# Batch 0's projections, parts and stack transfers of the first attention, and its clears, placed inside the LoRA stage ahead of it

## The diff under test

`attention` takes a function `first`, and calls it with a set of its own pieces before it opens its block; `lora_ffn` takes them as `ahead` and runs them inside its block. `f2` and `at1` are joined in this way; the second attention and the first LoRA stage keep their order. The attention's tiles are now allocated while those of the LoRA stage are live. The hidden layer's products leave PSUM bank 7 (`MISC`) alone from group 1 on and rotate over five banks instead of six.

```diff
 def lora_ffn(nc, m, name, prefetch=None, ahead=None):
-        hidden_banks = (4, 5, 6, 7, 2, 3)
+        rotated = (2, 3, 4, 5, 6) if ahead else (2, 3, 4, 5, 6, 7)
+        hidden_banks = [4, 5, 6, 7] + [rotated[n % len(rotated)] for n in range(FT * (GROUPS - 1))]
...
+            if ahead:
+                @block.sync
+                def _(sp):
+                    ahead.sp_first(sp)
...
             @block.gpsimd
+                if ahead:
+                    pool.wait_ge(k["dt"], 1)
+                    ahead.pool_clear(pool)
                 for g in range(GROUPS - 1):
                     group_power(nc, pool, m, g, k["stats"], k["power"])
+                    if ahead and g == 1:
+                        ahead.pool_parts(pool, 0)
...
             @block.tensor
+                    if ahead and g == 2:
+                        pe.wait_ge(k["h"], FT)
+                        ahead.pe_turn(pe)
+                    if ahead and g == 3:
+                        ahead.pe_k(pe, 0)
                     if g:
                         second(pe, g - 1)
+                    if ahead and g == 2:
+                        ahead.pe_q(pe, 0)
                 second(pe, GROUPS - 1)
...
             @block.scalar
+                    if ahead and g == 2:
+                        ahead.act_copy(act)
...
             @block.vector
                     residual_stats(nc, dve, m, g, k["stats"], k["x"], g + 1)
+                    if ahead and g == 0:
+                        dve.wait_ge(k["power"], 1)
+                        ahead.dve_norm(dve, 0)
+                    if ahead and g == 1:
+                        ahead.dve_evacuate(dve, 0)
+                        ahead.dve_parts(dve, 0)
+                        dve.wait_ge(k["power"], 2)
+                        ahead.dve_norm(dve, 1)
...
 def attention(nc, m, name, dram, a, rope, first=None):
+        def pool_clear(pool):
+            for r in range(STACKS):
+                clear_stack(r)
+            nc.gpsimd.memset(zero[:], 0.0).then_inc(k["zero"], 1)
+            clear_values(pool)
+
+        def sp_first(sp):
+            sp_puts(sp, 0)
+            sp_gets(sp, 0)
...
             @block.sync
-                puts(0)
-                gets(0)
+                if not first:
+                    puts(0)
+                    gets(0)
                 puts(1)
                 gets(1)
...
             @block.tensor
+                if first:
+                    pe_q(pe, 1)
+                    turn_group(nc, pe, m, 1, 1, k["xn"], k["xtp"])
+                    pe_k(pe, 1)
...
             @block.vector
+                if first:
+                    dve_evacuate(dve, 1)
+                for g in range(2 if first else 0, GROUPS):
                     normed_group(nc, dve, m, g, k["lp"], k["xn"])
+                if first:
+                    dve_parts(dve, 1)
...
             @block.gpsimd
                 last_power(nc, m, k["lp"])
+                if first:
+                    pool_parts(pool, 1)
...
-        lora_ffn(nc, m, "f2")
-
-        attention(nc, m, "at1", dram, m.w.a1, True)
+        attention(nc, m, "at1", dram, m.w.a1, True, first=lambda ahead: lora_ffn(nc, m, "f2", ahead=ahead))
```

More of the change, by code:

```diff
@@ L776, in _, with lora_ffn @@
                             ln(q + 1)
-def lora_ffn(nc, m, name, prefetch=None):
+def lora_ffn(nc, m, name, prefetch=None, ahead=None):
     w = m.w
@@ L799, in lora_ffn, with used_until @@
         DOWN, LOG, LOG_TOK, HOT = 0, 1, 2, 3
-        hidden_banks = (4, 5, 6, 7, 2, 3)
-        HB_N = len(hidden_banks)
+        rotated = (2, 3, 4, 5, 6) if ahead else (2, 3, 4, 5, 6, 7)
+        hidden_banks = [4, 5, 6, 7] + [rotated[n % len(rotated)] for n in range(FT * (GROUPS - 1))]
+        def used_until(n):
+            return max((i + 1 for i in range(n) if hidden_banks[i] == hidden_banks[n]), default=0)
         with nc.Block() as block:
@@ L817, in _ @@
                                         .to_broadcast([P, TILES, DIM]), ALU.add).then_inc(k["order"], 1)
+                if ahead:
+                    pool.wait_ge(k["dt"], 1)
+                    ahead.pool_clear(pool)
                 for g in range(GROUPS - 1):
                     group_power(nc, pool, m, g, k["stats"], k["power"])
+                    if ahead and g == 1:
+                        ahead.pool_parts(pool, 0)
             def up(g, f):
-                bank = hidden_banks[(g * FT + f) % HB_N]
+                bank = hidden_banks[g * FT + f]
                 nc.tensor.matmul(ps[:, bank, :], w.wi[:, f * P:(f + 1) * P], m.xt[:, 2 * g:2 * g + 2, PAD:],
@@ L831, in lora @@
             def lora(g, f):
-                bank, rows = hidden_banks[(g * FT + f) % HB_N], slice(f * ER, (f + 1) * ER)
+                bank, rows = hidden_banks[g * FT + f], slice(f * ER, (f + 1) * ER)
                 nc.tensor.matmul(ps[:, bank, :], w.lora_b[rows, f, f * P:(f + 1) * P], down_rows[rows, g, :], start=False,
@@ L880, in _ @@
                 for g in range(GROUPS):
+                    if g == 1:
+                        pe.wait_ge(k["dr"], GROUPS)
                     for f in range(FT):
@@ L883, in _ @@
                         if g:
[L884 to L889, removed]
+                            if used_until(n):
+                                pe.wait_ge(k["h"], used_until(n))
                             up(g, f)
@@ L914, in _ @@
                             act.wait_ge(k["o"], g - 1)
-                        nc.scalar.activation(h[:, g % 2, f, :], ps[:, hidden_banks[n % HB_N], :], ACT.Relu,
+                        nc.scalar.activation(h[:, g % 2, f, :], ps[:, hidden_banks[n], :], ACT.Relu,
                                              bias=w.wi_b[:, f:f + 1]).then_inc(k["h"], 1)
+                    if ahead and g == 2:
+                        ahead.act_copy(act)
             @block.vector
@@ L1128, in allowed_pairs, with attention @@
     return (chunk[None, :] <= chunk[:, None]) | (pos[None, :] <= pos[:, None] + LOOKAHEAD)
-def attention(nc, m, name, dram, a, rope):
+def attention(nc, m, name, dram, a, rope, first=None):
     JS, GS = 4, HEADS // 4
@@ L1317, in pe_out, with sp_puts @@
             ins.then_inc(k["out"], 1)
+        def sp_puts(sp, b):
+            if b >= 2:
+                sp.wait_ge(got[(b - 2) % STACKS], GOT * ((b - 2) // STACKS + 1))
+            for ready in (k["p0"], k["p1"], k["p2"]):
+                sp.wait_ge(ready, b + 1)
+            sp.dma_start(q_dram[b % 2].rearrange("c d h t -> (d h) c t"), parts[:, b % 2, 0]).then_inc(put[b % 2], 16)
+            for c in range(PARTS):
+                sp.dma_start(k_dram[b % 2, :, c].rearrange("a d h t -> (d h) a t"), parts[:, b % 2, 1])\
+                    .then_inc(put[b % 2], 16)
@@ new lines, in sp_gets @@
+        def sp_gets(sp, b):
+            r, part = b % STACKS, PARTS * HD
+            sp.wait_ge(put[b % 2], PUT * (b // 2 + 1))
+            if b < STACKS:
+                sp.wait_ge(k["clear"], 2 * (r + 1))
+            else:
+                sp.wait_ge(k["st"], KT * JS * (b - STACKS + 1))
+            for c in range(PARTS):
+                sp.dma_start(q_stack[c * part:(c + 1) * part, r, :, :].rearrange("p h t -> p (h t)"),
+                             q_dram[b % 2].rearrange("c d h t -> (c d) (h t)")).then_inc(got[r], 16)
+            sp.dma_start(k_stack[0:STACK, r, :, :].rearrange("p h t -> p (h t)"),
+                         k_dram[b % 2].rearrange("a c d h t -> (a c d) (h t)")).then_inc(got[r], 16)
@@ new lines, in dve_evacuate @@
+        def dve_evacuate(dve, b):
+            for n, (done, evacuated) in enumerate(((k["qp"], k["qe"]), (k["kp"], k["ke"]))):
+                dve.wait_ge(done, b + 1)
+                if rope:
+                    nc.vector.tensor_tensor(raw[:, b, n, :], misc, a.turns, ALU.mult).then_inc(evacuated, 1)
+                else:
+                    shift = a.bq[:, 0:1] if n == 0 else 0.0
+                    ins = nc.vector.tensor_scalar(parts[:, b, n, 0, :], misc[:, 0:SEQ], shift, None, ALU.add)
+                    if n:
+                        ins.then_inc(k["p0"], 1)
+                    nc.vector.tensor_scalar(qk[:, b, n, :], misc[:, 0:SEQ], shift, None, ALU.add)\
+                        .then_inc(evacuated, 1)
@@ new lines, in dve_parts @@
+        def dve_parts(dve, b):
+            dve.wait_ge(k["qe"], b + 1)
+            dve.wait_ge(k["ke"], b + 1)
+            if rope:
+                nc.vector.tensor_tensor(parts[:, b, :, 0, :], raw[:, b, :, 0:SEQ], raw[:, b, :, SEQ:], ALU.add)\
+                    .then_inc(k["p0"], 1)
+                dve.wait_ge(k["full"], b + 1)
+            dve.wait_ge(k["p0"], b + 1)
+            nc.vector.tensor_tensor(parts[:, b, :, 1, :], qk[:, 0 if rope else b], parts[:, b, :, 0, :], ALU.subtract)\
+                .then_inc(k["p1"], 1)
+            dve.wait_ge(k["p1"], b + 1)
+            dve.wait_ge(k["rest"], b + 1)
+            nc.vector.tensor_tensor(parts[:, b, :, 2, :], qk_rest[:], parts[:, b, :, 1, :], ALU.subtract)\
```

(78 more changed lines are left out.)

## The computation

```python
x = x + _L0_attn_a_ref(_layernorm(x), ...)      # state space
x = x + _L0_ffn_ref(_layernorm(x), ...)         # LoRA feed-forward
x = x + _L0_attn_b_ref(_layernorm(x), ...)      # long convolution
x = x + _L0_ffn_ref(_layernorm(x), ...)         # LoRA feed-forward, "f2"
x = x + _L1_attn_a_ref(_layernorm(x), ...)      # attention, 16 heads of 8, "at1"
...
def _L0_ffn_ref(x, ...):
    top1 = argmax(softmax(x @ gate_W.T + gate_b))
    base = x @ wi_W.T + wi_b
    for i in range(8):
        inter = relu(base + (x @ lora_A[i].T) @ lora_B[i].T)
        out += (top1 == i)[..., None] * (inter @ wo_W.T + wo_b)
def _L1_attn_a_ref(x, ...):
    q, k, v = heads(x @ w_qkv.T)
    q, k = rope(q), rope(k)
    return (softmax(q k^T / sqrt(8)) v) @ w_out.T + b_out
```

## Where the time went without the edit

| | us |
|---|---|
| median of 3 runs | 1197.46 |
| lowest, highest | 1189.33, 1203.91 |
| profiled execution, its own time | 1201.1 |
| span of the profile | 1199.8 |

### Its profile

One profiled execution on the slowest core, in us unless ns is written; L12 is line 12 of the kernel. 1 busy time (PEld: TensorE's weight loads), 2 busy tenths in 40 slices (PEclk: granted clock), 3 DMA queues, 4 the chain that ended last, 5 costly groups with the idle time before them and its releaser, 6 DMA issues. The chain is left out here.

```text
span 1199.8 us, 17874 instructions
## 1 busy us (share of the span) xinstructions
PE 908.1 (76%) x6006; PEld 560.7 (47%) x6006; DVE 775.8 (65%) x1640; ACT 519.2 (43%) x1014; POOL 531.2 (44%) x419
## 2 busy tenths in 40 slices
PE   3788888687982975888887939944689897884993
PEld 1233343233651453455444639822456564463981
DVE  6699999996248356677747763454566664776335
ACT  1787767431322310555566732221244444772220
POOL 3498979893043138445002136756131200212672
PEclk9898999898996986899998989975799999897997
DMA  6531414105500006233303011213523410001122
GB/s 228 186 117 70 143 44 143 44 1 135 146 2 1 1 1 181 73 106 91 85 2 141 1 42 43 49 42 96 130 68 95 107 42 2 1 2 44 41 47 78
DMA packets 69952, 86.02 MB, mean 72 GB/s; under 512 B 5696, under 2 KB 57896, under 8 KB 67176
## 3 DMA queue, kind: packets, MB, share of 16 engines
q1 hardware_dynamic: 66920, 78.84, 22.5%
q0 software_dynamic: 2944, 6.04, 2.0%
HBM read 65.30 MB, written 19.14 MB: 70 GB/s over the span
## 5 line engine op out<-in xcount | busy, mean ns | idle before, releaser
L1439 DVE TENSOR_REDUCE at_max<-psum 128x4 f32<-128x1024 f32 (+1 forms) x128 | 147.0, 1162 | 104.4 <-PE psum L1252 104.3
L1544 ACT ACTIVATE at_e<-psum 128x1024 f32<-128x1024 f32 (+1 forms) x128 | 122.7, 959 | 111.1 <-PE psum L1279 110.3
L456 POOL TENSOR_TENSOR h_state<-h_state,c_rows 128x1024 f32<-128x1024 f32 x64 | 151.4, 2385 | 19.9 <-DVE h_state L539 18.9
L288 POOL TENSOR_TENSOR ln_rstd<-ln_var_eps,minus_half 128x4 f32<-128x4 f32 x37 | 39.0, 1056 | 242.1 <-DVE ln_var_eps L281 242.1
L539 DVE TENSOR_TENSOR_SCAN h_state<-psum,h_state 128x1024 f32<-128x1024 f32 x64 | 144.4, 2282 | 2.3 <-ACT psum L734 0.9
L598 PE MATMUL psum<-h_state,ident 128*128 128x512 f32 x256 | 123.9, 614 | 1.6 <-POOL h_state L456 1.5
L734 ACT ACTIVATE psum<-delta,pack_early 128x510 f32<-128x510 f32 x128 | 82.4, 679 | 56.1 <-DVE h_state L539 55.9
L1279 PE MATMUL psum<-at_q_stack,at_k_stack 128*128 128x256 bf16 (+1 forms) x512 | 81.3, 271 | 9.1 <-DVE at_max L1439 7.4
L1252 PE MATMUL psum<-at_k_stack,at_q_stack 96*128 96x256 bf16 (+1 forms) x512 | 84.1, 283 | 4.7 <-DMA at_k_stack<-at_k_parts 4.7
L2192 ACT ACTIVATE ex_h_t<-psum 128x512 f32<-128x512 f32 x46 | 27.5, 597 | 127.5 <-PE psum L2109 127.5
L1293 PE MATMUL psum<-at_e,at_v 128*32 128x256 f32 (+1 forms) x1024 | 78.4, 380 | 0.4 <-ACT at_v L1559 0.3
(11 more groups left out here) (314 smaller groups left out, 2040.2 us busy)
## 6 DMA issues: line engine op xcount, KB each, us to landing
c_rows<-bc_rows_scratch SPq DMA_DIRECT2D x32, 512.0 KB, 3.7
at_k_parts<-at_qk_parts SPq DMA_DIRECT2D x48, 192.0 KB, 7.0
at_q_stack<-at_q_parts SPq DMA_DIRECT2D x48, 192.0 KB
at_k_stack<-at_k_parts SPq DMA_DIRECT2D x16, 576.0 KB
toeplitz<-kernel_scratch SPq DMA_DIRECT2D x8, 1024.0 KB, 11.1
b_rows<-bc_rows_scratch SPq DMA_DIRECT2D x20, 256.0 KB, 5.1
e_w<-in_m_w_dram SPq DMA_DIRECT2D x2, 2048.0 KB, 10.1
at_q_parts<-at_qk_parts SPq DMA_DIRECT2D x16, 192.0 KB, 3.9
```

The lines of the kernel that those rows point to most:

```text
L456: nc.gpsimd.tensor_tensor(h, h, cs[:, n:n + 1, :].to_broadcast([P, CH, BANK]), ALU.mult)\
L1439: nc.vector.tensor_reduce(mx[:, i, GS * j:GS * j + GS], slot_heads(("sq", s, i))[:, :, 0:key_end[i]], AX.X, ALU.max).then_inc(k["mx"], 1)
L1544: nc.scalar.activation(e[:, s % 2, i, :, lo:], slot_heads(unit)[:, :, lo:], ACT.Exp, scale=SCALE).then_inc(k["ex"], 1)
```

## Expected

A chain of latencies, not busy engines, was taken to bound the kernel, with GpSimd pacing SyncE's queue. Attention coming 11.4 us earlier, the 4.4 lost in the LoRA stage included, gave 1197.5 - 11.4 = 1186 us, 1176 to 1196 in 8 of 10.

## Measured

New time over old: 0.9938, so faster.

The changed kernel took 1187.98 us (median of 20 runs, 1182.11 to 1193.78), the kernel before 1195.97 us (20 runs). The ratio is 0.9938, interval 0.9919 to 0.9958: 7.4 us faster, with 5.0 to 9.7 us as the interval. The profiled execution, the slowest of the twenty, took 1193.78 us; its span is 1192.5 us.

The account below looks back on a forecast made before the run.

Parts of the forecast that it names:

- the clears cost nothing in the LoRA stage: GpSimd in the LoRA stage: all clears, about 13 us, fit between about 402 and its first power at 416.41.
- the LoRA stage ends 4.4 us later: VectorE: batch 0's work stands ahead of group 2's residual, moving it from 430.53 to 436.0 and the stage's end to 440.8.
- batch 0's head start brings its stack early: SyncE's queue: batch 0's puts start at about 435 instead of 449.77, so their gets land near 448.
- the maxima come 11.5 us earlier: SyncE in attention: with batch 2's split starting at 450.9 instead of 462.36, maxima go out at 465.5 instead of 476.97.
- the first scores, forecast 11.1 us earlier: Start of attention: first scores start near 451.6, once q and k of batch 2 are evacuated; before, 462.74.
- attention shifts as a whole: Behind the first scores and maxima nothing depends on anything else, so all of attention comes 11 to 11.5 us earlier.
- The feared case: LoRA stage: VectorE's block waits much longer for GpSimd and TensorE's k, the stage ends 15 us later; 1201 us.

## Looking back

### Why the kernel got faster, and by less than was forecast

**Main cause.** The kernel took 7.4 us less because the second score pass of attention started 7.97 us earlier, and it did so because two paths to one wait were shortened together. Times here count from the masking of the LoRA rows, VectorE's multiply into `f_lora_down_t`, since the stages ahead of it do not run alike in every execution. Puts are a batch's stores to DRAM, gets its loads back, landing is the time from the first put to the first get of the same batch, and the split is GpSimd's making of batch 2's bf16 parts. The second score pass waits for batch 0's maxima, which SyncE issues behind batch 2's gets, and those wait for batch 2's puts to land. Two paths end there: GpSimd's split of batch 2 plus at least 4.13 us of landing, and batch 1's gets plus 10.1 to 10.7 us, because batch 2's puts land behind the 1152 KB that batch 1's gets load. In the kernel before both ended together: 69.80 (the put) + 4.13 = 73.93 and 63.46 + 10.14 = 73.60, and batch 2's gets went out at 74.08. The change moved both, the split's end by 8.64 us and batch 1's gets by 7.79, and the second scores came 7.97 us earlier.

Either alone brings less. With the clears alone moved, the split ended 5.47 us earlier and the second scores 0.81, and the kernel took 1193.8 us beside 1195.3. With batch 0 moved but the clears of two stacks and of the values left behind, the second scores came 4.60 us earlier and the kernel took 1194.5. There batch 1's gets were as early as in the changed kernel (55.64), and the split's end, 64.83, held the maxima. 0.81 and 4.60 do not add up to 7.97: an AND of two paths, not a sum of two parts. That the second path is the data of the gets was shown by cutting them to 72 KB: with only the clears moved, batch 2's puts then landed in 4.14 us instead of 8.64, and the second scores started 4.60 us earlier.

The Trainium skill, page "DMA: Bandwidth & Descriptors", section "Queues, rings and completion order", says that each DMA engine takes descriptors in ring order and that SyncE owns one row of rings. The traces fit this: 8.64 us of landing behind full gets, 4.14 behind light ones.

**That the clears cost nothing in the LoRA stage: right.** They ran from 401.85 to 414.57 of the span, where GpSimd had nothing else to do; its first power started 15.1 us after the masking of the LoRA rows before and after.

**That the LoRA stage ends 4.4 us later: right in size, in part by luck,** 4.19 us. The forecast put all of it on VectorE, whose work there ended 3.60 us later. The rest is SyncE, which still issued batch 0's gets: with batch 0's transfers back in attention the next block opened 0.58 us sooner.

**That batch 0's head start brings its stack early: true, but it was not what paid.** The forecast listed the puts' 15 us head start first among what is given back. With batch 0's puts and gets back at the start of attention, 7.27 us later, the kernel took 1189.06 us (ratio to before 0.9945, the changed kernel's 0.9938) and the second scores moved by 0.16 us. That tests half of the head start; the puts still went out 7.81 us earlier than in the kernel before. What batch 0 had to do was to be out of the way. Batch 1's parts, next in VectorE's program, were then done 4.89 us earlier, and batch 1's puts no longer landed behind batch 0's gets: 4.17 us instead of 7.07. The two make the 7.79 us of batch 1's gets. This split is read from the rows; no run moved one of them alone.

**That the maxima come 11.5 us earlier: the term that was mis-sized.** They came 8.26 us earlier, and the first scores, forecast 11.1 us earlier, 7.84. The forecast had the split start at 450.9 of the span, 49.6 from the masking, and added its 8.7 us and a short landing. Counted from the masking it put the maxima at 64.2; they went out at 67.39. Of the 3.2 us, 1.8 are batch 1's parts: the norms of groups 2 and 3, ahead of them on VectorE, took 3.08 us for eight, while sixteen took 4.19 before, and the parts were done at 51.4 instead of 49.6. The other 1.4 were missing in the sum: with parts done at 49.6, batch 1's gets go out at 49.6 + 0.1 + 4.17 = 53.9, batch 2's no sooner than 10.14 behind them, at 64.0, and the maxima 1.58 later at 65.6, however early the split ends. The forecast had only GpSimd pace the queue and counted nothing for this path. The split ended 2.8 us later than forecast, but that is not what held the end: with the norms moved behind batch 1's parts those parts were done at 49.7, the split ended 2.53 us earlier, and batch 2's gets went out at 64.14, 1.67 us earlier, as batch 1's gets had (1.73). Whether the 1.8 us could be had was not shown, for in that kernel the late norms pushed the first scores back by 5.86 us; it took 1188.2 us.

**That attention shifts as a whole: right until batch 3.** The shift of ScalarE's copies of the heads was 7.77 us for batches 0 to 2 and 6.27 from batch 3 on; with batch 0's transfers back in attention it was 7.6 from the first batch to the last. The 1.5 us went in one stretch. The rows give the stretch of the span and its length, the busy us and number of instructions of TensorE's matmuls, its weight loads, VectorE, ScalarE and GpSimd, then the granted clock; first before, then after:

```profile
558.00:562.00 4.00, 2.53 (x26) 1.46 (x28) 3.97 (x4) 1.11 (x2) 3.92 (x4) 1.00 0.00 0
562.00:566.00 4.00, 3.67 (x42) 1.81 (x34) 2.72 (x4) 2.72 (x4) 3.86 (x6) 1.00 0.01 2
```

```profile
550.00:554.00 4.00, 2.53 (x26) 1.46 (x28) 3.96 (x4) 1.10 (x2) 3.92 (x4) 1.00 0.00 0
554.00:558.00 4.00, 3.68 (x27) 1.49 (x20) 1.90 (x3) 2.34 (x3) 3.86 (x6) 0.61 0.01 2
```

TensorE did the same 2.53 us of work in the 4 us ahead, and the clock then stayed at 2.4 GHz in one trace and averaged 0.61 in the other, so for most of the stretch it was at 1.2 GHz: 3.68 us of busy time held 27 matmul records, where 3.67 had held 42. The same loss of 1.5 us shows in two of the five other profiles, the one with part of the clears back in attention and the one with batch 1's gets cut. Why it falls in one trace and not in another stays open; it is not shown to come from the change. The Trainium skill, page "TensorE: Matmul & The Clock Gate", section "Part 1: The HAM clock gate (the "warmup" mystery)", says that the gate does not start anew with a kernel and that its moments vary from run to run. That would fit; no run here shows it to be the cause.

**The whole kernel.** The forecast of 1186 us for a gain of 11.4 was 2 us below the 1187.98 measured, and the gain was 7.4 (5.0 to 9.7). The time came closer than the gain in part by luck: the forecast started from 1197.5, the median of three runs, and twenty gave 1195.97. The second scores' 7.97 us and the 6.27 us left at the end of attention both lie in that interval; the runs do not tell them apart. The feared case, a LoRA stage 15 us longer, did not come near.

### What to carry to other kernels

Before moving work off a path, look for the second path that ends at the same wait. Take each distance between issues in the DMA queue and subtract: if a put lands 4.3 us after its issue and 10.6 us after the gets ahead of it, ask which of the two distances repeats elsewhere. In this kernel a put issued behind a large load in the same queue paid for the load's data, so an early transfer is worth most where it is gone when the next one comes.

### What the runs showed of the hardware that was not expected

- Four puts of 192 KB each landed in 4.1 to 4.3 us with little ahead of them in SyncE's queue, and in the main longer the closer they followed gets of 1152 KB: 4.75 us at 4.6 us behind the last get, 4.65 at 4.0, 5.36 at 3.4, 5.51 at 3.2, 6.59 to 7.07 at 2.3 and 8.64 at 0.6.
- VectorE's norms of 128x128 took 1.11 us for four in the LoRA stage, 3.08 us for eight in the changed attention block and 7.92 us for eight beside GpSimd's split of batch 2. The Trainium skill, page "SBUF — State Buffer", section "SBUF: two separate sides", says that VectorE (in a two-port mode, or with two inputs in SBUF) and GpSimd share a port pair that one of them holds for a whole instruction. The rows agree with a block rather than a slow-down: beside the split a norm took 1.29 us at the median, 0.34 in the kernel before, and 1.26 is the length of one GpSimd operation there; GpSimd's two operations at that moment took 2.52 us, as they do elsewhere (2.48).
- A fall of TensorE's granted clock (0.61 over 4 us in the changed kernel) shifted everything behind it by 1.5 us in three of seven profiles, a fifth of what this change brought.
